# Attention's extended operands as 128-row images in DRAM, loaded 1 MB at a time

**Profiler page.** One profiled execution on the slowest core, in us unless ns is written; L12 is line 12 of the kernel. 1 busy time (PEld: TensorE's weight loads), 2 busy tenths in 40 slices (PEclk: granted clock), 3 DMA queues, 4 the chain that ended last, 5 costly groups with the idle time before them and its releaser, 6 DMA issues. The chain is left out here.

```text
span 725.5 us, 13171 instructions
## 1 busy us (share of the span) xinstructions
PE 582.6 (80%) x4618; PEld 469.6 (65%) x4618; DVE 401.6 (55%) x1016; ACT 293.0 (40%) x688; POOL 296.7 (41%) x295
## 2 busy tenths in 40 slices
PE   3899859999906569998898999976689968999950
PEld 2688749889804447566467666644568857999940
DVE  5726914554447397756774854703852763454527
ACT  3362315555402206525352652652344222555530
POOL 5463487777508532100200110000436277777730
PEclk9999969999957957999889999979598996999985
DMA  9431123353225896604640770000243003333338
GB/s 253 148 92 48 33 81 105 106 183 102 82 73 176 217 254 174 101 2 131 151 71 10 222 121 2 3 1 1 69 148 110 1 10 95 102 103 104 108 94 311
DMA packets 49710, 76.17 MB, mean 105 GB/s; under 512 B 7312, under 2 KB 29520, under 8 KB 49616
## 3 DMA queue, kind: packets, MB, share of 16 engines
q1 hardware_dynamic: 38448, 47.93, 22.6%
q0 software_dynamic: 10688, 27.28, 14.5%
q10 hardware_dynamic: 512, 0.13, 0.1%
HBM read 46.28 MB, written 29.10 MB: 104 GB/s over the span
## 5 line engine op out<-in xcount | busy, mean ns | idle before, releaser
L1715 DVE TENSOR_REDUCE peak<-psum 128x1 f32<-128x512 f32 x224 | 91.1, 483 | 25.4 <-PE psum L1438 24.8
L1425 PE MATMUL psum<-kx,qx 63*128 63x256 f32 (+2 forms) x256 | 88.8, 431 | 6.1 <-DMA qx<-extended_qk 4.4
L1438 PE MATMUL psum<-mask_b,ident_b 64*128 64x128 bf16 x1024 | 79.0, 237 | 0.0
L1180 POOL DMA_DIRECT2D qx<-extended_qk x16 | 9.4, 592 | 157.7 <-DMA extended_qk<-qklo 143.7
L1473 PE MATMUL psum<-qx,kx 64*128 64x512 f32 (+1 forms) x128 | 57.6, 485 | 15.7 <-DMA qx<-neg_peak 8.8
L1338 ACT ACTIVATE probs<-psum 128x896 f32<-128x896 f32 x64 | 58.8, 919 | 26.7 <-PE psum L1438 26.3
L1425 PEld LDWEIGHTS psum<-kx,qx 63*128 63x128 f32 x256 | 44.4, 209 | 15.9 <-issue 4.8
L1438 PEld LDWEIGHTS psum<-mask_b,ident_b 64*128 64x128 bf16 x1024 | 41.1, 103 | 19.5 <-issue 9.0
L120 PE MATMUL psum<-a_eguhi,a_xnlo 128*128 x156 | 49.2, 357 | 3.1 <-issue 1.8
L120 PE MATMUL psum<-b_eguhi,b_xnlo 128*128 x156 | 49.2, 357 | 3.0 <-DVE b_xnlo L951 1.7
L1560 PE MATMUL psum<-probs,vx 128*32 128x128 f32 (+3 forms) x512 | 42.6, 486 | 1.6 <-DVE peak L1715 1.0
(11 more groups left out here) (350 smaller groups left out, 1828.3 us busy)
## 6 DMA issues: line engine op xcount, KB each, us to landing
extended_qk<-qkhi SPq DMA_DIRECT2D x32, 256.0 KB, 5.9
kx<-extended_qk SPq DMA_DIRECT2D x16, 384.0 KB, 4.9
qx<-extended_qk POOLq DMA_DIRECT2D x16, 384.0 KB, 9.0
extended_qk<-qklo SPq DMA_DIRECT2D x16, 256.0 KB, 6.4
probs<-mixed SPq DMA_DIRECT2D x3, 1024.0 KB, 16.0
raw<-in_wg SPq DMA_DIRECT2D x16, 176.0 KB, 2.4
raw<-in_wu SPq DMA_DIRECT2D x16, 176.0 KB, 2.7
raw<-in_wd SPq DMA_DIRECT2D x16, 176.0 KB
```

The source lines that it names most:

```text
L1180: eng.dma_start(dst.bitcast(F32), extended_qk[b % 2, n, feats].rearrange("(h d) g c -> (d g) h c", d=HD))\
L1425: pe.matmul(psum[:, bank, col:col + keys], qx[q // 2 % 2][u][rows, j, i * P:(i + 1) * P], kx[q // 2 % 2][u][rows, j, 0:keys], start=col == ...
L1438: last[t] = pe.matmul(out, ident_b[half_of(t), h, :], mask_b[half_of(t), h, which, :], start=False, stop=h == 1, skip_group_check=True)
L1715: last = nc.vector.reduce_max(peak[:, at:at + 1], psum[:, ring[m % len(ring)], col:col + (i + 1) * P], AX_X)
```

**Timings so far.**

| | us |
|---|---|
| median of 3 runs | 731.69 |
| lowest, highest | 725.74, 732.4 |
| the profiled execution's own time | 727.29 |
| its span | 725.5 |
| PE busy | 582.6 (80%) |
| VectorE (DVE) busy | 401.6 (55%) |
| ScalarE (ACT) busy | 293.0 (40%) |
| GpSimd (POOL) busy | 296.7 (41%) |

**Reference program.**

```python
def attention(x, Wqkv, b_qkv, Wout, b_out):           # B, S, D = 4, 512, 256; H = 16, hd = 16
    q, k, v = split(x @ Wqkv.T + b_qkv)                # each (B, S, H, hd)
    scores = einsum('bqhd,bkhd->bhqk', q, k) / sqrt(hd)
    scores = scores + slopes[:, None] * arange(1 - S, 1)   # ALiBi: by key, per head
    scores = where(causal, scores, -1e9)
    ctx = einsum('bhqk,bkhd->bqhd', softmax(scores), v)
    return ctx @ Wout.T + b_out

def ffn(x):                                            # top 2 of 8 experts, and 2 shared
    w, idx = top_k(sigmoid(x @ gate.T), 2);  w = 2.5 * w / w.sum()
    return shared(x) + sum(w * expert[idx](x))         # SwiGLU, 176 hidden units an expert

x = x + 0.5 * ffn(layernorm(x))
x = x + attention(layernorm(x))
x = x + 0.5 * ffn(layernorm(x))
```

**Change tried.** The operands of a batch become images in DRAM, `operands[batch % 2][keys or queries][pair][head of the pair][64 rows][512]`, which have all 64 rows of each head. Their constant rows (ALiBi, ones, zeros) are stored by SyncE during the first FFN, from a row of zeros that GpSimd makes in `hid_lo` and from the input `aug`. A projection quarter is stored into rows 0 to 47, and one load fills the 128 partitions of a unit's `kx` or `qx`. All loads are SyncE's; GpSimd no longer clears `kx` and `qx`, loads their constant rows or loads queries. The quarters are projected in the order queries, queries, keys, keys. The second unit of batch 0 is loaded ahead of the mixed tokens of batches 2 and 3, and batch 1 is stored only when the first peaks are placed. The stores of constant rows end before the mixed tokens of batch 0 are loaded.

```diff
+        operands = nc.dram_tensor("operands", (2, 2, HPT, 2, P // 2, S), F32).ap()
...
+                    sp.wait_ge(zeros_made, 1)
+                    n_rows = P // 2 - ALIBI_ROW - 3
+                    for v in range(2):
+                        for t in range(2):
+                            keys, queries = operands[v, 0, :, t], operands[v, 1, :, t]
+                            for rows in (keys, queries):
+                                sp.dma_start(rows[:, ALIBI_ROW + 2:PEAK_ROW, :], hid_lo[0:HPT * n_rows, NSH - 1, :].bitcast(F32))\
+                                    .then_inc(rows_stored, 16)
+                            sp.dma_start(queries[:, PEAK_ROW, :], hid_lo[0:HPT, NSH - 1, :].bitcast(F32)).then_inc(rows_stored, 16)
+                            sp.dma_start(keys[:, ALIBI_ROW:ALIBI_ROW + 2, :], aug_in[t][0:2].rearrange("r h c -> h r c"))\
+                                .then_inc(rows_stored, 16)
+                            sp.dma_start(queries[:, ALIBI_ROW:ALIBI_ROW + 2, :], aug_in[t][2:4].rearrange("r h c -> h r c"))\
+                                .then_inc(rows_stored, 16)
+                            sp.dma_start(keys[:, PEAK_ROW, :], aug_in[t][2]).then_inc(rows_stored, 16)
+                    sp.wait_ge(rows_stored, 4 * 6 * 16)
...
+                    if first and j == ZEROS_AT:
+                        pool.wait_ge(down_done, N3)
+                        nc.gpsimd.memset(hid_lo[:, NSH - 1, :].bitcast(F32), 0.0).then_inc(zeros_made, 1)
...
-        extended_qk = nc.dram_tensor("extended_qk", (2, 4, P, 3, S), F32).ap()
-
         small_loaded = sem("small_loaded")
         bv_loaded = sem("bv_loaded")
-        aug_loaded = [[sem(f"aug_loaded{v}{u}") for u in range(2)] for v in range(2)]
-        zeroed = sem("zeroed")
...
-        EXTEND = 2 * 16
+        EXTEND = 16
...
-        ORDER = (0, 2, 1, 3)
-
-        def extend(eng, w, b, u, t):
-
-            feats = slice(UH * HD * u, UH * HD * (u + 1))
-            rows = slice((P // 2) * t, (P // 2) * t + ALIBI_ROW)
-            dst, n = ((kx[b % 2][u][rows], 2 + t), (qx[b % 2][u][rows], t))[w]
-            eng.dma_start(dst.bitcast(F32), extended_qk[b % 2, n, feats].rearrange("(h d) g c -> (d g) h c", d=HD))\
-                .then_inc(extended[w][u], 16)
+        ORDER = (0, 1, 2, 3)
+
+        def extend(eng, w, b, u):
+
+            heads = operands[b % 2, w, u * UH:(u + 1) * UH].rearrange("h t r c -> (t r) h c")
+            eng.dma_start((kx, qx)[w][b % 2][u][:, :, :].bitcast(F32), heads).then_inc(extended[w][u], 16)
...
+                    w, t = 1 - n // 2, n % 2
                     for s, done in enumerate((qkhi_done, qklo_done)):
                         sp.wait_ge(done, b * 4 + p + 1)
                         for g in range(3):
                             if PARTS[n // 2][g] == s:
-                                sp.dma_start(extended_qk[b % 2, n, :, g, :], qk[s][:, n, :].bitcast(F32))\
-                                    .then_inc(split_stored, 16)
+                                rows = operands[b % 2, w, :, t, 0:ALIBI_ROW, :].rearrange("h (d g) c -> h d g c", g=3)
+                                sp.dma_start(rows[:, :, g, :], qk[s][:, n, :].bitcast(F32)).then_inc(split_stored, 16)
 
                 def store_and_extend(b):
                     if b >= 2:
                         sp.wait_ge(late_scores, (b - 1) * H)
-                    for t in range(2):
-                        for p in (2 * t, 2 * t + 1):
+                    for w in (1, 0):
+                        for p in (2 - 2 * w, 3 - 2 * w):
                             store(b, p)
-                        if b == 1:
-                            sp.wait_ge(peak_placed, PLACED)
-                        sp.wait_ge(split_stored, (b * 4 + 2 * t + 2) * STORED)
-                        if b < 2 and t == 0:
-                            sp.wait_ge(aug_loaded[b][0], 6 * 16)
-                        extend(sp, 0, b, 0, t)
+                        sp.wait_ge(split_stored, (b * 4 + 4 - 2 * w) * STORED)
+                        extend(sp, w, b, 0)
 
                 def extend_second(b):
-                    if b < 2:
-                        sp.wait_ge(aug_loaded[b][1], 6 * 16)
-                    for t in range(2):
-                        extend(sp, 0, b, 1, t)
+                    for w in (1, 0):
+                        extend(sp, w, b, 1)
 
                 store_and_extend(0)
+                extend_second(0)
                 for c in range(2, NCH):
                     load_mixed(c)
                 sp.dma_start(wout[:, :, :], wout_in.rearrange("(k p) n -> p k n", p=P)).then_inc(small_loaded, 16)
                 sp.dma_start(bo[:, :], bo_in.partition_broadcast(P)).then_inc(small_loaded, 16)
-                extend_second(0)
+                sp.wait_ge(peak_placed, PLACED)
...
-                def extend_queries(b):
-                    if b == 1:
-                        pool.wait_ge(peak_placed, PLACED)
-                    if b >= 2:
-                        pool.wait_ge(late_scores, (b - 1) * H)
-                    for t in range(2):
-                        pool.wait_ge(split_stored, (b * 4 + 2 * t + 2) * STORED)
-                        if b < 2 and t == 0:
-                            pool.wait_ge(aug_loaded[b][0], 6 * 16)
-                        extend(pool, 1, b, 0, t)
-
-                def extend_second_queries(b):
-                    if b < 2:
-                        pool.wait_ge(aug_loaded[b][1], 6 * 16)
-                    for t in (1, 0):
-                        extend(pool, 1, b, 1, t)
-
-                for v in range(2):
-                    if v == 1:
-                        extend_queries(0)
-                        extend_second_queries(0)
-                        pool.wait_ge(xt_done, TT)
-                    for u in range(2):
-                        pool.memset(kx[v][u][:, :, :].bitcast(F32), 0.0).then_inc(zeroed, 1)
-                        pool.memset(qx[v][u][:, :, :].bitcast(F32), 0.0).then_inc(zeroed, 1)
-                        pool.wait_ge(zeroed, 4 * v + 2 * u + 2)
-                        own = slice(u * UH, (u + 1) * UH)
-                        loaded = aug_loaded[v][u]
-                        for t in range(2):
-                            peak_row = slice((P // 2) * t + PEAK_ROW, (P // 2) * t + PEAK_ROW + 1)
-                            rows = slice((P // 2) * t + ALIBI_ROW, (P // 2) * t + ALIBI_ROW + 2)
-                            pool.dma_start(kx[v][u][peak_row, :, :], aug_in[0][2:3, own, :]).then_inc(loaded, 16)
-                            pool.dma_start(kx[v][u][rows, :, :], aug_in[t][0:2, own, :]).then_inc(loaded, 16)
-                            pool.dma_start(qx[v][u][rows, :, :], aug_in[t][2:4, own, :]).then_inc(loaded, 16)
                 pool.wait_ge(small_loaded, SMALL)
 
                 def add_bias(b):
                     tokens = x[:, bass.ds(b * TT, TT), :]
                     nc.gpsimd.tensor_tensor(tokens, tokens, bo[:, :].unsqueeze(1).broadcast_to([P, TT, D]), ALU.add).then_inc(bias_added, 1)
 
-                extend_queries(1)
+                pool.wait_ge(xt_done, TT)
                 add_bias(0)
 
                 def body(b, ahead):
                     if ahead:
                         pool.wait_ge(xt_done, b * TT + TT)
                         add_bias(b + 1)
-                        pool.wait_ge(peak_placed, (b * 2 + 2) * PLACED)
-                        extend_second_queries(b + 1)
-                    if ahead == 2:
-                        extend_queries(b + 2)
```

More of the change, by code:

```diff
@@ L45 @@
 LAG = 2
+ZEROS_AT = 4
 RING = 4
@@ L107, in build @@
                   ident_in, iota_in, spare, weight, dma_sems)
-        ffn(nc, "a_", True, (wqkv, bqk, mask_b, ident_b, wqkv_in, bqk_in, maskq_in), x, xt, ident, psum, *ffn_in)
-        attention(nc, x, xt, ident, psum, wqkv, bqk, mask_b, ident_b, bv_in, bo_in, wout_in, aug_in,
+        ffn(nc, "a_", True, (wqkv, bqk, mask_b, ident_b, wqkv_in, bqk_in, maskq_in, operands, aug_in), x, xt, ident, psum, *ffn_in)
+        attention(nc, x, xt, ident, psum, wqkv, bqk, mask_b, ident_b, bv_in, bo_in, wout_in, operands,
                   signals, mixed, weight)
@@ L253, in ffn @@
         if first:
-            wqkv, bqk, mask_b, ident_b, wqkv_in, bqk_in, maskq_in = attn
+            wqkv, bqk, mask_b, ident_b, wqkv_in, bqk_in, maskq_in, operands, aug_in = attn
+            zeros_made = sem("zeros_made")
+            rows_stored = sem("rows_stored")
             apart = sb("apart", [P, P], F32)
@@ L1044, in _, with attention @@
                         normalise_apply(nc, x, 0, TT, moments, rstd, 0, xt_attn, 0, xt_done)
-def attention(nc, x, xt, ident, psum, wqkv, bqk, mask_b, ident_b, bv_in, bo_in, wout_in, aug_in, signals,
+def attention(nc, x, xt, ident, psum, wqkv, bqk, mask_b, ident_b, bv_in, bo_in, wout_in, operands, signals,
               mixed, weight):
```

**Estimate beforehand.** The prediction took the PE as waiting for transfers where attention begins and PE-bound afterwards. Gains of 2.4 and about 3 us, less 1 and 0.5, were summed as -4 to -5 on 731.7, giving 727 us, range 719 to 735.

**Effect.** Run time went up by 2.9%.

The changed kernel takes 744.37 us (743.69 to 746.26) against 730.87 us for the kernel before: 1.029 times as long, 95% interval 1.024 to 1.034. The forecast was 727 us, range 719 to 735.

A forecast was written before the change was run, and what follows sets the result against it.

The forecast's parts named there:

- The change leaves the PE-bound stretches after the beginning alone.: After attention's beginning (218 to 300 us): the change acts only in that beginning and leaves the later PE-bound stretches alone.
- The stores of unit 0 still land near 244 us.: Ahead of batch 0's first maxima: unit 0's stores land near 244 us as before, the last issued at 236.3.
- 2.4 us earlier: First wait, for extended operands before the first maxima: the last operand load lands at about 250.5 us, for about 252.9 before.
- The peaks land 3 us sooner, as batch 1's stores now wait for them.: Second wait, before the first scores: negated peaks land in 2.0 us instead of about 5.3, giving about 3 us.
- the 12 stores named: Before the first scores: 12 stores of batch 1 (3 MB), under which the peaks took about 5.3 us to land.
- 1 MB loads take 4.6 us and 2 more to land.: Key load before the first maxima: 1 MB at 222 to 235 GB/s takes 4.6 us, 6.5 with landing.
- Batch 1's later start gives back 1 us.: Batch 1's operands start from the placed peaks; two store-and-load rounds take about 24 us against 26 available; 1 us allowed.
- The constant rows and the memset cost 0.5 us.: First FFN: about 2 MB of constant rows stored while SyncE is idle; 0.5 us allowed for GpSimd's new memset.
- The sum is -4 to -5 us.: Whole kernel: gains at the two waits less what is given back come to -4 to -5 us on 731.7.
- The way to the other side that was named: Attention's beginning: late mixed loads hold VectorE, peaks and batch 1's stores; both waits grow, about 739 us; slower by over 1%: 0.10.

**Why the prediction was wrong.**

The main cause of the measured outcome, 744.4 us where 730.9 stood before: each store of split queries or keys used only half of the DMA engines, since its rows in the images are 8 blocks of 16 where they had been 128 rows at one even pitch. Six stores of 256 KB took 11.1 us for 7.4, at 159 GB/s for 253, with the DMA share at 0.48 for 0.69, and each left 8 small packets where it had left 16. With the features laid out so that the stores' outer dimension is 16 and all else of the change kept, the kernel took 723.8 us beside 744.2 for the change as it is and 730.4 for the kernel before. With the blocks of 16 put into the kernel before and nothing else, that kernel took 1.041 times as long.

Point by point:

- "The change leaves the PE-bound stretches after the beginning alone." Missed, and the largest single part: of the 17.6 us between the two profiled executions, 7.2 arose from batch 1's first maxima to batch 3's. The operands of batches 2 and 3 are stored and loaded while the batch ahead of them is computed, in a chain that starts when the first quarter of their projection is split and must end before their first maxima. In the kernel before this chain took 18.7 us in batch 2 from the first store to the issue of unit 0's last load, and nobody waited; with slow stores it took 24.9, and the PE waited 4.22 us in batch 2 and 5.09 in batch 3. That the profile showed no wait there meant slack. Its size was never worked out: the transfers of the kernel before were through at about 357.7 and 421.3 us, for first maxima at 361.70 and 424.63, so it was 3 to 4 us. The chain grew by 6.2 us in batch 2, where it also began 2.0 us later behind batch 1's first maxima, and by 8.3 us in batch 3.
- "The stores of unit 0 still land near 244 us." This is the step that failed in the sum: the term was taken over from the kernel before, where the number of bytes was the same, without asking whether the new DRAM pattern is spread over the engines alike. They landed at 252.4. The first maxima began at 259.4, not 2.4 us earlier than 252.97 but 6.4 later, of which 2.5 lie ahead of attention. The delay came by a way that the forecast did not have, and not by the wait for `kx`: ScalarE may overwrite the split queries only when batch 0's stores have landed, waited 7.85 us for them (3.90 before), and the PE's next projection, which runs ahead of the first maxima, waited 5.42 us with it (1.47 before). Behind this wait the granted clock was 0.50, the lower level, and the projection's 12 matmuls took 5.4 us, for 3.1 at 1.00 in the kernel before. The maxima followed at once.
- "The peaks land 3 us sooner, as batch 1's stores now wait for them." Right: the PE's wait fell from 6.19 to 2.99 us, and the peaks were not under batch 1's stores. The load on the queue before had been read too high, though: of the 12 stores named, six (1.5 MB) were issued ahead of the first scores, and the other six only from 276.06 us.
- "1 MB loads take 4.6 us and 2 more to land." Near in size (median 6.8 us to landing for queries, 7.8 for keys), but by luck: the 4.6 us came from 222 to 235 GB/s, while loads into 128 partitions ran at 369, and those into 48 in the kernel before at 173. In the kernel with its stores on all engines, the first maxima waited for the key load until 5.5 us after its issue, where the forecast had 6.5. With each load split into two of 64 partitions and the stores at one even pitch, the kernel took 1.015 times the kernel before, for 0.994 with whole loads and the stores on all engines.
- "Batch 1's later start gives back 1 us." The PE waited 5.64 there, by the same two rounds of slow stores; with the stores on all engines this wait is gone.
- "The constant rows and the memset cost 0.5 us." Not settled: attention began 2.5 us later in one execution of the changed kernel and 0.4 us earlier in another, and storing the rows twice gave 1.034 (1.029 to 1.038) against the change's 1.029 (1.024 to 1.034).
- "The sum is -4 to -5 us." The terms as they stand add up to -3.9 to -4.2: 2.4 and 3 to 3.3 gained, 1 and 0.5 given back. The slip is small beside the miss of 17 us.
- The way to the other side that was named, mixed tokens landing behind 3 MB of operands and holding VectorE, did not happen: the wait for the peaks fell, and VectorE's one wait for mixed tokens was 2.2 us in both kernels.
- The forecast's sum holds for the design once the stores use all engines: 723.8 us is 0.994 of the kernel before (0.990 to 0.998), some 1.5 to 7 us less. In that kernel's trace, counted from where attention begins, the first maxima came 2.3 us earlier (2.4 forecast), the first scores 5.7 earlier (5.7 with the peaks' 3.3), and batch 1's first maxima 3.6 earlier (4.7 forecast).

**What to carry to other kernels.**

When a DRAM layout is changed for the sake of the loads, look at the pattern it gives the stores: count the slowest dimension that is left after rows at even pitch are merged, and read the DMA share while only that transfer runs; here one at half, with work queued, was the sign that half of the engines had none. The number of small packets that each transfer leaves, 8 for 16 here, is a second sign. Here a permutation of the weights done on the host brought 16 outside, and the kernel was 20.5 us faster for it. And a chain of transfers that nobody waits for has a slack with a size; work it out before something in the chain is touched.

**What the runs showed of the hardware.**

- The engines' share and the rate are separate readings. Stores with 8 outside: share 0.47 to 0.48, 159 GB/s, in two executions of the changed kernel and in the kernel before with blocks of 16. Loads into 48 partitions: share 1.03, 173 GB/s in the kernel before, and 1.05, 206 GB/s, with the blocks of 16. Loads into 64: share 1.04, 213 GB/s. Loads into 128: share 1.00, 369 GB/s.
- A store of 128 rows left 16 packets of under 512 B when its DRAM side had 128 rows at one pitch or 16 outside, and 8 when it had 8 outside.
- Pairing partial loads did not help: in the kernel before, two queues loaded 48 partitions each at once, and together moved 173 GB/s (206 with the blocks of 16), less than one load into 128.
- A store with 8 outside also took SyncE longer to issue: at least 565 ns, for 319 to 332 with 128 rows at even pitch; with 16 outside and two pitches it stayed near the slower figure (at least 517 ns), so most of it goes with the pattern's second pitch, and not with the number of engines.
